# Opening of a transformer block: order of layer-norm offsets, GpSimd's normalisation and Gram products

### What is the reference?

```python
xn = (x - mean(x)) / sqrt(var(x) + 1e-5)           # per token
# attention without softmax, 32 heads of 8 features
q, k, v = split(xn @ Wqkv.T + b)
ctx = (q @ k.T) @ v                                # per head
attn = groupnorm(ctx) @ out_w.T + out_b            # per head, over its 8 features and all tokens
# feed-forward: mixing of neighbours, 9 paths, one chosen per token
xm = mix[0] * xn[t-1] + mix[1] * xn[t] + mix[2] * xn[t+1]     # zero at the edges
scores = tanh(xm @ Wo1 + bo1) @ Wo2 + bo2
path = argmax(scores)
ffn = layernorm(xn + (xm @ W1[path] + b1[path]) @ W2[path] + b2[path]) * gamma + beta
out = x + attn + ffn
```

### Which lines change?

The offset of a pair is computed ahead of the statistics of later tiles; GpSimd normalises by subtracting the mean and multiplying by the power, and so waits for its own power instead of VectorE's offset; odd tile 5 is taken ahead of the last power; ScalarE normalises tiles 2 and 4 ahead of copies of transposes; TensorE takes two Gram tiles (odd one first) ahead of each of the first two transposes; and there are 16 warm-up products instead of 19.

```diff
-WARM = 19
+WARM = 16
...
             def normalise_odd(p):
-                pool.wait_ge(x_shift_ready, p + 1)
+                pool.wait_ge(rstd_ready, p + 1)
                 pool.nop(nofuse=True)
                 t = 2 * p + 1
-                nc.gpsimd.tensor_scalar(xn[:, t, 0:D], x_sb[:, t, :], x_rstd[:, t:t + 1], x_shift[:, t:t + 1],
-                                        ALU.mult, ALU.add).then_inc(xn_odd_ready, 1)
+                nc.gpsimd.tensor_scalar(xn[:, t, 0:D], x_sb[:, t, :], x_mv[:, t, 0:1], x_rstd[:, t:t + 1],
+                                        ALU.subtract, ALU.mult).then_inc(xn_odd_ready, 1)
...
(normalise_last: the same operands and operations as normalise_odd)
...
             x_pow(2)
+            normalise_odd(2)
             x_pow(3)
-            normalise_odd(2)
             normalise_odd(3)
             normalise_last()
...
             normalise_even(0)
+            normalise_even(1)
             transposed(0)
-            normalise_even(1)
             center(0, 0, 1)
             center(0, 1, 1)
+            normalise_even(2)
             transposed(1)
-            normalise_even(2)
             center(1, 0, 1)
...
             x_statistics(3)
             x_offset(0)
             x_variance(1)
+            x_offset(1)
             identity()
             x_statistics(4)
             x_statistics(5)
-            x_offset(1)
+            x_variance(2)
             x_statistics(6)
-            x_variance(2)
             x_statistics(7)
+            x_offset(2)
             x_variance(3)
-            x_offset(2)
             mix_left(0, 0, 1)
+            mix_left(0, 1, 1)
             x_offset(3)
-            mix_left(0, 1, 1)
             mix_right(0, 0, 1)
...
             def gram_tile(t):
                 normalised(t)
-                if t == 0:
+                if t == 1:
                     pe.wait_ge(ones_made, 1)
...
-                              start=(t == 0 and c == 0), stop=(t == TILES - 1 and c == DC - 1), skip_group_check=True)
+                              start=(t == 1 and c == 0), stop=(t == TILES - 1 and c == DC - 1), skip_group_check=True)
...
             warm_up()
+            gram_tile(1)
+            gram_tile(0)
             transposes(0)
-            gram_tile(0)
-            gram_tile(1)
+            gram_tile(3)
+            gram_tile(2)
             transposes(1)
-            gram_tile(2)
-            gram_tile(3)
             transposes(2)
             gram_tile(4)
             gram_tile(5)
```

### Where does the old version spend its time?

The page is one execution under the profiler, slowest core; times in us unless marked ns, Lnnn a source line. Parts: engine busy times, 40 slices in busy tenths (PEclk is TensorE's granted clock), DMA queues, the critical chain, the costliest instruction groups (busy, mean ns, idle before and its releaser), DMA issues.

```text
span 68.3 us, 1175 instructions; the slowest of 8 cores (67.5 to 68.3 us)
## 1 busy us (share of the span) xinstructions
PE 63.4 (93%) x388; PEld 52.7 (77%) x388; DVE 54.1 (79%) x162; ACT 32.9 (48%) x58; POOL 27.2 (40%) x33
## 2 busy tenths in 40 slices
PE   3999998999999999999999999999999999999900
PEld 1333686898889874599889787999999999999900
DVE  4437886998999939966777998689967999899960
ACT  0430399769769599696991493995030000000000
POOL 3104779900000039216392079299399400500400
PEclk9999999999999999999999999999999999999999
DMA  0495599999920000000000000000000002200444
GB/s 0 133 317 202 70 365 410 270 293 297 279 107 3 0 0 10 0 0 0 0 5 0 0 0 10 0 0 0 0 0 0 0 10 73 81 5 0 154 163 145
DMA packets 3014, 5.80 MB, mean 85 GB/s; under 512 B 432, under 2 KB 2480, under 8 KB 2880
## 3 DMA queue, kind: packets, MB, share of 16 engines
q1 hardware_dynamic: 2400, 5.13, 24.0%
q10 hardware_dynamic: 576, 0.52, 2.2%
q0 software_dynamic: 32, 0.07, 0.3%
HBM read 4.68 MB, written 1.05 MB: 84 GB/s over the span
## 4 chain that ended last, share of the span: by engine, by line
PE 76%; DVE 6%; DMA 6%; POOL 4%; issue 3%; DVEq 1%; POOLq 0%
PE ps_bank L921 24%; PE ps_bank L997 13%; DMA x_sb<-x 6%; PE ps_bank L1093 5%; PE ps_bank L978 4%; PE ps_bank L958 4%; PE ps_bank L981 3%; PE ps_bank L984 3%; PE ps_bank L928 3%; PE ps_bank L1011 2%; DVE x_stats L538 2%; POOL x_rstd L284 2%; POOL xn L292 2%; PE ps_bank L946 2%; PE ps_bank L1041 1%
## 5 line engine op out<-in xcount | busy, mean ns | idle before, releaser
L306 POOL TENSOR_TENSOR hm_lo<-hm,hm_hi 128x512 fp32r<-128x512 f32 (+1 forms) x10 | 12.7, 1284 | 9.5 <-ACT hm_hi L419 9.4
L997 PE MATMUL ps_bank<-xm,w_sb 128*128 128x256 f32 x40 | 9.6, 381 | 0.0
L921 PE MATMUL ps_bank<-w_hi,hm_hi 128*128 128x256 f32 x32 | 9.4, 295 | 0.0
L921 PE MATMUL ps_bank<-w_hi,hm_lo 128*128 128x256 f32 x32 | 9.0, 280 | 0.0
L921 PE MATMUL ps_bank<-w_lo,hm_hi 128*128 128x256 f32 x32 | 9.0, 280 | 0.0
L1162 PE MATMUL ps_bank<-warm 128*128 128x512 bf16 x19 | 6.9, 548 | 1.2 <-DVE warm L809 1.2
L631 DVE SCALAR_TENSOR_TENSOR hm<-chosen,late_sb,ps_bank 128x512 f32<-128x512 bf16 (+1 forms) x10 | 7.0, 741 | 1.3 <-ACT chosen L387 1.1
L997 PEld LDWEIGHTS ps_bank<-xm,w_sb 128*128 128x128 f32 x40 | 7.2, 190 | 0.8
L321 POOL TENSOR_TENSOR z_rstd<-z_var,minus_half 128x2 f32<-128x2 f32 x4 | 3.4, 856 | 9.8 <-DVE z_var L777 9.8
L311 POOL TENSOR_TENSOR w_lo<-w_sb,w_hi 128x256 fp32r<-128x256 f32 x4 | 2.8, 726 | 11.3 <-ACT w_last L407 11.3
L394 ACT ACTIVATE ps_bank<-ps_bank,early_sb 128x512 f32<-128x512 f32 (+1 forms) x10 | 6.2, 654 | 1.2 <-PE ps_bank L984 1.2
(11 more groups left out here) (141 smaller groups left out, 148.5 us busy)
## 6 DMA issues: line engine op xcount, KB each, us to landing
w_sb<-w SPq DMA_DIRECT2D x2, 640.0 KB, 8.4
attn_w_sb<-attn_w SPq DMA_DIRECT2D x1, 1280.0 KB, 7.7
late_sb<-late SPq DMA_DIRECT2D x1, 896.0 KB, 10.4
out<-x_sb SPq DMA_DIRECT2D x3, 256.0 KB, 2.2
x_sb<-x ACTq DMA_DIRECT2D x4, 128.0 KB, 4.7
x_sb<-x SPq DMA_DIRECT2D x4, 128.0 KB, 4.5
out<-x_sb SPq DMA_DIRECT2D x2, 128.0 KB, 1.8
early_sb<-early POOLq DMA_DIRECT2D x1, 73.0 KB, 4.5
```

Of the source, the lines that this page charges most:

```text
L306: nc.gpsimd.tensor_tensor(hm_lo[g][0:r, j, :], hm[0:r, j, :], hm_hi[g][0:r, j, :].bitcast(F32), ALU.subtract).then_inc(hm_lo_ready, 1)
L921: last = mm(ps, a, r, start=(i == 0 and not started), stop=(i == len(todo) - 1 and ended))
L997: last = mm(ps_h[n][:, toks], w1_sb[:, c, chunk(j)], xm[:, c, GT * g + PT * first:GT * g + PT * (first + pairs)], start=(c == 0), stop=(c ...
```

### How fast was the old version?

| what | value |
|---|---|
| time, median of 3 runs | 70.25 us (70.17 to 70.4) |
| time of the profiled execution | 70.09 us |
| its span, first to last instruction | 68.3 us |
| PE busy (TensorE) | 63.4 us, 93% |
| DVE busy (VectorE) | 54.1 us, 79% |
| ACT busy (ScalarE) | 32.9 us, 48% |
| POOL busy (GpSimd) | 27.2 us, 40% |
| chain that ended last, share of the span | PE 76%, DVE 6%, DMA 6%, POOL 4% |

### What did the forecast say?

TensorE sets the pace, with ScalarE deciding when the third transposes start; 0.25 us of the 0.37 us gap and the work before it are won. Likeliest time 69.98 us, range 69.6 to 70.4 us.

### Did it help?

New time over old: 1.0282, so slower.

The changed kernel takes 72.28 us (median, 72.08 to 72.36); the kernel before takes 70.25 us. The ratio is 1.0282 with a 95% interval of 1.0258 to 1.0306: slower by 2.03 us. The span of the profiled execution grew from 68.3 to 70.5 us.

A forecast was written before the change was run, and what follows sets the result against it.

The forecast's parts named there:

- what a normalised tile costs on GpSimd: GpSimd's odd tiles, no longer waiting for VectorE's offset: the first about 0.3 us earlier, odd tile 5 about 0.8 us.
- the bound by ScalarE: Ahead of the third transposes: ScalarE decides, normalising tile 4 until about 11.6 us; they start near 11.85 instead of 12.10.
- the forecast's sum: At the third transposes: 0.25 us won of the 0.37 us gap and the work before it, not 0.7 us.
- a gain at the third transposes reaches the end whole: Behind TensorE's one wait: waits follow TensorE without a gap almost to the end, so the earlier start counts; 0.25 us won.
- The named way to the slow side: VectorE's mixing: later copies push the right taps beyond 14.4 us, TensorE waits for mixed tiles, time 70.5 us.

### Why was the prediction wrong?

It forecast 69.98 us, a little faster; the kernel took 72.28, against 70.25 before.

**The step that failed: what a normalised tile costs on GpSimd.** The forecast let the first odd tile come 0.3 us earlier and odd tile 5 about 0.8 us earlier, because neither waits for VectorE's offset any more. That moved the start of the instruction and silently kept its length, 0.59 us, although the change also swaps its operations from multiply-then-add to subtract-then-multiply. The new form takes 1.23 us even with none of VectorE's taps beside it. Five tiles cost 3.4 us more, the last one is ready at 16.84 in place of 13.71 us, and after its former slack of about 1.0 us the fourth transposes start 2.2 us late. TensorE never waits again behind them, so the end moves with them.

**This is the main cause of the outcome: a subtraction in GpSimd's pair makes a tile take 1.24 in place of 0.57 us. It was shown from both sides.** With only the pair of operations put back, on the same operand tiles and with the same waits and orders, a tile took 0.57 us and the kernel 70.13 us. With only the pair put into the kernel before, the time went to 72.16 us. With add in place of subtract, one word, a tile took 0.57 us and the kernel 69.97 us. With the subtraction in second place a tile again took 1.24 us. Which part of GpSimd's work on a subtraction takes the time is not seen in a trace and stays open.

**What held: the bound by ScalarE.** The forecast said that ScalarE's normalisation of tile 4 would release the third transposes near 11.85 us, not GpSimd. In the changed kernel GpSimd's tile 5 released them after all, after a wait of 0.5 us. With the former operations put back, they started at 11.93 us, and the wait ahead of them (0.5 us) was released by exactly ScalarE's tile 4. Relative to the first statistics, which began at 4.60 us before and at 4.70 there, that is 11.93 - 4.70 = 7.23 in place of 12.10 - 4.60 = 7.50 us: 0.27 us won; the forecast's sum has 0.25, and its time of 69.98 us takes off 0.27. That it came so close is partly luck. Tile 4 ended about 0.1 us later than forecast (11.83 - 0.10 = 11.73 us for 11.6), and the hand-over from it took 0.10 us, where the forecast had the 0.25 us that the one from GpSimd took before.

**A second step was too large: that a gain at the third transposes reaches the end whole.** With the former operations put back, the fourth transposes came 0.11 us earlier relative to the first statistics (14.73 - 4.70 = 10.03 in place of 14.74 - 4.60 = 10.14 us), and the last product ended 0.06 us earlier (64.21 - 4.70 = 59.51 in place of 64.17 - 4.60 = 59.57 us). GpSimd's last tile was ready only 0.10 us ahead of the fourth transposes there: its slack of about 1.0 us was gone even without the subtraction. That this tile held them back is argued from that hand-over; no experiment took it away. In the time the gain can't be told from zero: that run stood at 0.9971 of the kernel before (0.9936 to 1.0005).

**The named way to the slow side was another one.** It had TensorE wait for VectorE's taps, with 70.5 us. The right taps ended at 15.36 us in the slow kernel, later than the 13.98 us of before, but the TensorE wait that carried into the end was for tile 6 on GpSimd (1.2 us). With the former operations put back they ended at 14.36 us, 0.28 us later relative to the first statistics, as the forecast allowed (up to 0.3 us later), and TensorE had no wait for them.

**The longest wait was not the cause.** The slow kernel's list of waits is led by 1.4 us ahead of the first Gram product, and it would be natural to blame the order with Gram products first. The kernel with the former operations has a wait of 1.5 us at the same place and takes 70.13 us, so this wait does not separate the two. On core 3 of the kernel with the subtraction in second place it is absent, and the fourth transposes wait 1.1 us for GpSimd all the same. This does not make it free: with the former operations put back, the chain that ended last runs through it, from the first odd tile (ready at 7.64 us) over the Gram products and the first transposes to ScalarE's copy at 9.73 us and its tile 4.

### What carries over to other kernels?

An instruction that gets other operations or operands is a new instruction: its duration has to be read from a row of that very form, or stand in the sum as unknown with both ends priced, even where the algebra is equal and the count of operations is the same. Look at how many such instructions follow one another on the engine and at the slack behind the last of them: by the rows, an estimate, the 0.55 us that the last tile lost would have fitted into the slack of about 1.0 us behind it, but the 3.4 us of five in a row did not. And when the result has several waits, the one to explain first is the last, behind which the pacing engine never waits again, and not the longest; the chain that ended last tells which waits it passes through.

### What did the runs show of the hardware?

- On GpSimd, a `tensor_scalar` on 128x256 float32 with two per-partition scalars took 0.55 to 0.59 us for multiply-then-add and add-then-multiply, and 1.23 to 1.26 us with a subtraction in either place (the first three tiles in GpSimd's order; traces of the slowest cores, and of core 3 for the subtraction in second place). The Trainium skill, GPSIMD Engine Reference, section "3.1 Elementwise — side-by-side cycle accounting", gives one port-bound rate per element for k up to 2; if k counts the operations per element, these forms would be alike, and the runs here do not agree, 0.57 against 1.24 us.
- Subtraction as such is not that dear: GpSimd's `tensor_tensor` subtraction of two 128x256 float32 tiles (output fp32r) took 0.73 us, less than the `tensor_scalar` with one tile, two columns and a subtraction.
- The last two tiles in GpSimd's order took longer with both forms: 0.95 us each in the kernel before, 1.76 and 1.50 us after the change. VectorE's taps, which read two tiles and a column from SBUF, ran beside them (in the changed kernel the first of the two ran from 13.60 us and taps from 13.53 to 15.36); no run took the taps away. The Trainium skill, GPSIMD Engine Reference, section "8. Key points", says that GpSimd shares its SBUF interfaces with VectorE and contends with instructions of two SBUF inputs; the last two tiles agree. Odd tile 5 of the changed kernel does not show it: it took 1.23 us from 11.49 us, although two left taps ran from 11.98 us:

```profile
11.98 0.87 DVE L558 SCALAR_TENSOR_TENSOR xm<-xnT,early_sb,xm 128x256 f32<-128x256 f32 x2
```
